# Top-16 probabilities times values: the values become the weights, on four column tiles

## The diff under test

The values of a head, widened to 32 columns (16 values, the rest ones), become the weights, and the turned probabilities move. Two heads times two chunks stand on four column tiles of 32. So the sums run once for two slots, between the two runs of transposes of every second slot. The result stands turned in FO: every four slots ScalarE copies it to f_kept, TensorE transposes it back into R as a new use (f_back0 to f_back3), and VectorE divides from there and empties R. f_pt has four places and not two. The uses f_o, f_out and f_vals move by one to three slots, as do their readers.

```diff
...
-R_USES = (("q1", 0), ("spread3", -1), ("k1", 0), ("f_k1", -2), ("v1", 0), ("f_o", -3), ("a_out", -1),
-          ("q2", 0), ("spread0", 0), ("k2", 0), ("f_out", -3), ("v2", 0), ("turn_f", -1),
-          ("q3", 0), ("spread1", 0), ("k3", 0), ("f_q0", -1), ("v3", 0), ("turn_a", 1), ("f_k0", -1),
-          ("q0", 1), ("spread2", 0), ("k0", 1), ("v0", 1), ("f_vals", -1), ("f_q1", -1))
+R_USES = (("q1", 0), ("spread3", -1), ("k1", 0), ("f_k1", -2), ("v1", 0), ("f_back3", -3), ("a_out", -1),
+          ("q2", 0), ("spread0", 0), ("k2", 0), ("f_o", -3), ("v2", 0), ("f_back0", -2), ("turn_f", -1), ("f_out", -3),
+          ("q3", 0), ("spread1", 0), ("k3", 0), ("f_q0", -1), ("v3", 0), ("f_back1", -2), ("turn_a", 1), ("f_k0", -1),
+          ("q0", 1), ("spread2", 0), ("k0", 1), ("v0", 1), ("f_back2", -2), ("f_q1", -1), ("f_vals", -1))
...
-        v_f = pair("v_f", [P, CH, H, HD + 1])
+        v_f = pair("v_f", [P, CH, H, 2 * HD])
...
-        f_pt = sb("f_pt", [P, 2, 2, CH, P])
+        f_pt = sb("f_pt", [P, CH, 2, CH, P])
+        f_kept = sb("f_kept", [P, 2 * P])
...
-            def f_v(s, par, i, n, e):
+            def f_v(s, par, i, n):
                 p, c = divmod(i, CH)
-                pe.wait_ge(f_t_ready, 2 * n + e + 1)
-                if c == 0 and e == 0:
-                    wait(pe, f_norm, 4 * s + p)
-                    if i == 0:
+                pe.wait_ge(f_t_ready, 2 * n + 2)
+                if c == 1:
+                    wait(pe, fo_emptied, 4 * s + p)
+                    if i == 1:
                         pe.wait_ge(r_emptied, r_use(s + 1, "f_vals"))
-                at = (2 * c + e) * (HD + 1)
                 for k in range(CH):
-                    m = pe.matmul(FO[:, at:at + HD + 1], f_pt[:, i % 2, e, k, :], v_f[par][:, k, 2 * p + e, :],
-                                  start=(c == 0 and e == 0 and k == 0), stop=(k == CH - 1), skip_group_check=True)
-                if e:
-                    m.then_inc(f_pv, 1)
+                    for u in range(4):
+                        m = pe.matmul(FO[32 * u:32 * u + 32, (c // 2) * P:(c // 2 + 1) * P], v_f[par][:, k, 2 * p + u % 2, :],
+                                      f_pt[:, c - 1 + u // 2, u % 2, k, :], start=(c == 1 and k == 0), stop=(k == CH - 1),
+                                      skip_group_check=True)
+                m.then_inc(f_pv, 1)
+            def f_back(b, s, p):
+                fill(b, f"f_back{p}")
+                pe.wait_ge(fo_emptied, 4 * s + p + 1)
+                for c in range(2):
+                    m = pe.transpose(R[:, c * P:(c + 1) * P], f_kept[:, c * P:(c + 1) * P], ident[:, :])
+                m.then_inc(r_filled, 1)
...
-                    turn_rows(b, "f_o", f_o, f_norm, 4 * (b - 2))
+                    f_back(b, b - 3, 3)
+                if t in (6, 10, 14) and there(b - 2):
+                    f_back(b, b - 2, t // CH - 1)
                 if t == 3 and there(b - 1):
                     out_a(b, b - 1, (2, 3))
                 if t == 5 and there(b - 3):
+                    turn_rows(b, "f_o", f_o, r_emptied, r_use(b, "f_back3"))
+                if t == 7 and there(b - 3):
                     out_f(b, b - 3)
...
-                if f:
-                    f_v(*f, 0)
+                if f and f[2] % 2:
+                    f_v(*f)
                 if turned:
                     turn_f(turned[2], turned[3], 1, 0)
-                if f:
-                    f_v(*f, 1)
...
-            def keep_f(i, n, e):
+            def keep_f(s, i, n, e):
                 act.wait_ge(f_turned, 2 * n + e + 1)
-                wait(act, f_pv, n - 1)
-                nc.scalar.copy(f_pt[:, i % 2, e, :, :], TB[:, :].rearrange("p (c n) -> p c n", c=CH)).then_inc(f_t_ready, 1)
+                wait(act, f_pv, n // 2 - 1 if isinstance(n, int) else SLOTS1 // 2 * s + i // 2 - 1)
+                nc.scalar.copy(f_pt[:, i % CH, e, :, :], TB[:, :].rearrange("p (c n) -> p c n", c=CH)).then_inc(f_t_ready, 1)
+            def empty_fo(b, s, p):
+                act.wait_ge(f_pv, 8 * s + 2 * p + 2)
+                before = (b, "f_back3") if p == 0 else (b, f"f_back{p - 1}") if p < 3 else (b - 1, "f_back2")
+                if r_exists(*before):
+                    act.wait_ge(r_emptied, r_use(*before))
+                nc.scalar.copy(f_kept[:, :], FO[:, 0:2 * P]).then_inc(fo_emptied, 1)
...
+                f = pair_at(b, par, t, F_SLOTS + 4)
+                if f and f[2] % CH == CH - 1:
+                    empty_fo(b, f[0], f[2] // CH)
...
-                dve.wait_ge(f_pv, CH * (4 * s + p + 1))
+                dve.wait_ge(r_filled, r_use(b, f"f_back{p}"))
                 if p == 0 and r_exists(b, "f_o"):
                     dve.wait_ge(r_emptied, r_use(b, "f_o"))
-                acc = FO[:, 0:H * (HD + 1)].rearrange("p (c e d) -> p c e d", c=CH, e=2)
+                acc = R[:, 0:2 * P].rearrange("p (c e d) -> p c e d", c=CH, e=2)
                 inv = f_inv[:, :].rearrange("p (c e) -> p c e", c=CH)
                 own.then(V.reciprocal(inv.unsqueeze(3), acc[:, :, :, HD:HD + 1]))
                 V.tensor_tensor(f_o[:, :, 2 * p * HD:(2 * p + 2) * HD].rearrange("p c (e d) -> p c e d", e=2),
                                 acc[:, :, :, 0:HD], inv.unsqueeze(3).to_broadcast([P, CH, 2, HD]), ALU.mult
-                                ).then_inc(f_norm, 1)
+                                ).then_inc(r_emptied, 1)
...
-                p = pair_at(b, par, t, F_SLOTS + 4)
-                if p and p[2] % CH == CH - 1:
-                    f_n(b, p[0], p[2] // CH)
+                if t == 3 and there(b - 3):
+                    f_n(b, b - 3, 3)
+                if t in (7, 11, 15) and there(b - 2):
+                    f_n(b, b - 2, t // CH - 1)
                 if t == 4 and there(b - 1):
                     a_h(b, par)
-                if t == 6 and there(b - 3):
+                if t == 8 and there(b - 3):
                     f_h(b, b - 3, 1 - par)
-                if t == 15 and there(b - 1):
-                    f_vals(b, b - 1, 1 - par)
+                if t == 0 and there(b - 2):
+                    f_vals(b - 1, b - 2, par)
...
```

More of the change, by code:

```diff
@@ L1179, in layer1 @@
         f_pv = sem("f_pv")
-        f_norm = sem("f_norm")
+        fo_emptied = sem("fo_emptied")
         out_stored = sem("out_stored")
@@ L1276, in one @@
                     load(b + 1, 1 - par)
-                if t == 6 and r_exists(b, "f_out"):
+                if t == 8 and r_exists(b, "f_out"):
                     wait_apart(sync, (weights_in, LOADS), (r_emptied, r_use(b, "f_out")))
@@ L1331, in one @@
                     rotate("k", b, s, j, k_swapped, k_rotated)
-                if t == 7 and there(b - 1):
+                if t == 9 and there(b - 1):
                     residual_f(b, par)
@@ L1511, in second_use @@
                     f_qk(b, b - 1, "f_k0", 2)
-                if t == 14 and there(b - 1):
+                if t == 15 and there(b - 1):
                     f_vals(b, b - 1)
@@ L1585, in second_use @@
                     empty(b, "f_k1", k_f[:, 1, :], bias=f_bqk[:, 3:4], scale=1.0)
-                if t == 2 and there(b - 3):
+                if t == 5 and there(b - 3):
                     empty(b, "f_o", f_ot[:, :])
@@ L1630, in one @@
                     if turned:
-                        keep_f(turned[2], turned[3], e)
+                        keep_f(turned[0], turned[2], turned[3], e)
                     if f:
```

## The program it belongs to

```python
x = x + (conv3(x) + pos_b)                          # per channel, along the sequence
q, k, v = split(x @ qkv_w.T + qkv_b)                # 8 heads of 16 features
logits = einsum('bmd,bpd->bmp', q * scale, k)       # 512 x 512 for each head
_, idx = top_k(logits, 16)
attn = softmax(einsum('bmd,bmkd->bmk', q * scale, k[idx]))
out = einsum('bmk,bmkd->bmd', attn, v[idx])
return merge_heads(out) @ wo_w.T + wo_b
```

## Baseline

| what | value |
|---|---|
| time, median of 3 | 8068.59 us (8060.89 to 8069.78) |
| profiled execution: time, span | 8085.46 us, 8083.7 us |
| busy over the span | PE 85%, DVE 77%, POOL 65%, ACT 47% |
| layer 1, 5850 to 6950 us: PE, DVE, ACT, POOL busy | 1051.69, 939.15, 654.81, 515.62 us |
| granted TensorE clock, 0 to 5700 us and 5850 to 6950 us | 0.72 and 0.96 |

### One profiled run, no edit

One profiled execution on the slowest core, in us unless ns is written; L12 is line 12 of the kernel. 1 busy time (PEld: TensorE's weight loads), 2 busy tenths in 40 slices (PEclk: granted clock), 3 DMA queues, 4 the chain that ended last, 5 costly groups with the idle time before them and its releaser, 6 DMA issues. The chain is left out here.

```text
span 8083.7 us, 152053 instructions
## 1 busy us (share of the span) xinstructions
PE 6841.3 (85%) x44352; PEld 5890.3 (73%) x44352; DVE 6194.3 (77%) x29017; ACT 3775.3 (47%) x10994; POOL 5222.4 (65%) x5147
## 2 busy tenths in 40 slices
PE   7878888788888888878788888855999999999999
PEld 6877777777787877777777787753666666666667
DVE  4777777777777777777777777763889888888886
ACT  3434444344444444444444443433666555565653
POOL 2777777777777777777777777774444444444443
PEclk7767777776776767777777677767999999999995
DMA  1333333333333333333333333332000000000000
GB/s 60 102 103 103 103 103 103 103 103 102 104 102 103 104 102 103 103 102 103 102 104 102 103 104 102 104 103 65 22 17 22 17 17 20 19 17 20 20 10 5
DMA packets 260996, 607.74 MB, mean 75 GB/s; under 512 B 75184, under 2 KB 110000, under 8 KB 260144
## 3 DMA queue, kind: packets, MB, share of 16 engines
q0 software_dynamic: 198656, 541.33, 22.8%
q1 hardware_dynamic: 61616, 59.07, 2.1%
HBM read 558.17 MB, written 8.39 MB: 70 GB/s over the span
## 5 line engine op out<-in xcount | busy, mean ns | idle before, releaser
L398 POOL DMA_INDIRECT rows<-experts_dram,idx_of x4096 | 4002.9, 977 | 1265.1 <-issue 1247.7
L1299 POOL TENSOR_TENSOR f_p<-f_s,f_e 128x512 f32<-128x512 f32 x512 | 639.9, 1269 | 1260.8 <-DVE f_s L1688 1066.2
L552 PE MATMUL S<-rows,weights_diag_of 128*128 128x128 f32 x6144 | 1032.7, 347 | 333.7 <-ACT weights_diag_of L712 328.3
L552 PEld LDWEIGHTS S<-rows,weights_diag_of 128*128 128x128 f32 x6144 | 1004.5, 260 | 360.1 <-ACT weights_diag_of L712 328.3
L948 DVE CUSTOM_DVE_ANT_0 rows<-rows,q_tok_of 128x128 f32<-128x128 f32 x4096 | 969.6, 286 | 367.5 <-DMA rows<-experts_dram,idx_of 366.7
L448 PEld LDWEIGHTS nr_bank<-h_t_of,w_hh 128*128 128x128 f32 x8192 | 1088.1, 213 | 213.7 <-DVE h_t_of L845 167.7
L448 PE MATMUL nr_bank<-h_t_of,w_hh 128*128 128x16 f32 x8192 | 1081.1, 275 | 137.3 <-DVE h_t_of L845 137.1
L712 ACT ACTIVATE weights_diag_of<-ident,val 128x128 f32<-128x128 f32 x3072 | 918.2, 389 | 30.3 <-DVE val L963 30.3
L448 PE MATMUL z_bank<-h_t_of,w_hh 128*128 128x16 f32 x4096 | 623.9, 286 | 0.0
L643 ACT ACTIVATE tr<-r_in 128x64 f32<-128x64 f32 x512 | 131.6, 257 | 1003.6 <-DVE r_in L826 1003.6
L448 PEld LDWEIGHTS z_bank<-h_t_of,w_hh 128*128 128x128 f32 x4096 | 589.9, 222 | 0.0
(11 more groups left out here) (215 smaller groups left out, 14036.7 us busy)
## 6 DMA issues: line engine op xcount, KB each, us to landing
rows<-experts_dram,idx_of POOLq DMA_INDIRECT x4096
swapped_q<-raw_q SPq DMA_DIRECT2D x128, 128.0 KB, 2.0
swapped_k<-raw_k SPq DMA_DIRECT2D x128, 128.0 KB, 2.0
pe_rows<-pe_dram SPq DMA_DIRECT2D x64, 64.0 KB, 1.9
hidden<-h_of SPq DMA_DIRECT2D x64, 64.0 KB, 2.1
h_a_seq<-hidden SPq DMA_DIRECT2D x16, 256.0 KB, 2.8
out<-f_out SPq DMA_DIRECT2D x16, 256.0 KB, 2.3
emb<-tok_w_dram,tile_ids POOLq DMA_INDIRECT x64, 2.5
```

The costliest lines, as they stand in the source:

```text
L398: pool.indirect_dma_start(out=rows[:, j, :], out_offset=None, in_=d["experts"], in_offset=bass.IndirectOffsetOnAxis(ap=idx[par][:, j:j + 1 ...
L552: m = pe.matmul(S[0][:, 0:P], weights_diag[g % 2][:, j, :], rows[:, g * GS + j, P:2 * P], start=(g == 0 and j == 0), stop=(g == UP_GROUPS ...
L1299: pool.tensor_tensor(f_p[:, i % 2, e, :], f_s[:, i % 2, e, :], f_e[:, i % 2, e, :], ALU.mult).then_inc(f_probs, 1)
```

## Expected

TensorE was taken to pace most of layer 1: 1.9 - 0.15 - 0.75 = 1.0 us for two slots, 88 us over 16 sequences with 5.5 pairs, less 25 us of holds, about 60 us; predicted 8,010 us, range 7,925 to 8,110.

## Measured

The edit saved 1.6% of the run time.

The changed kernel takes 7937.37 us (7931.47 to 7939.95), against 8068.75 us: ratio 0.9838, 95% interval 0.9821 to 0.9855, 131 us less.

A forecast was written before the change was run, and what follows sets the result against it.

The forecast's parts named there:

- passes of 40 ns: Layer 1's top-16 sums: likeliest time of a four-tile pass, range 28 to 64 ns; 1.3 us for two slots, 1.9 us less.
- 0.15 us of transposes back: Layer 1, TensorE: two transposes back each four slots, costing 0.15 us for two slots by half of the 0.59 us run.
- 0.75 us of new waiting for the copy: Slots without sums: nothing stands between the transposes into bank TB; its copy takes 0.587 us, 0.75 us with handoffs.
- TensorE pacing 11 of 16 slots: Layer 1: TensorE sets the pace in about 11 of 16 slots, VectorE in the other 5.
- 1.0 us by 5.5 pairs and 16 sequences: Layer 1: net saving for two slots, times the pairs paced by TensorE in all sequences, 88 us.
- the holds of the shared bank R: Layer 1: R held four more times a sequence until VectorE has read it, 0.4 us each, 25 us in all.
- the slow passes seen in the middle: Top-16 sums at the lower clock: 8 passes took 1.52 us, not 0.80 us; used in the strongest slower case.
- The clock's sign: TensorE: idler stretches would let its clock fall more often, the strongest way to slower; chance of slower 0.25.
- The feared slower case: Layer 1: more low-clock stretches together with four-tile passes of 64 ns give about 8,150 us; chance of slower 0.25.
- sixteen stretches of 10 us: Layer 1: one more lower-clock stretch in each sequence, some 10 us longer.

## Review

### Why it got faster, and why by twice the forecast

**The main cause.** TensorE sets the pace in most of layer 1, and its time in the top-16 sums fell from 3.20 us to 1.01 us for a pair of slots. With 17 moving columns and 128 columns of weights a pass took 100 ns, and 105 ns with 64 moving columns, so it was nearly all loading. With the values as 32-column weights on four column tiles in turn, a pass takes 32 ns. When the same passes ran eight in a row on one tile they took 75 ns and the kernel 8045.27 us, against 7937.37 us. When they were made three times over, 2.76 us for a pair, the time was 8067.45 us, the kernel before's within the error. So the tiles' overlap carries 108 of the 131 us.

The other 23 us are for the most part not TensorE's time in the sums. With eight passes in a row on one tile a pair costs TensorE 2.39 us, 0.75 us of waiting for the copy and 0.11 us of transposes back, 3.25 us against 3.20 us before, and the kernel was still 20 us faster than the kernel before (ratio 0.9974, 0.9962 to 0.9985). With the passes three times over a pair costs 3.62 us, and the time was the same. The traces show where the difference lies: in ten sequences of the middle the gain of 83 us falls to 5 us with the first of these kernels and turns into a loss of 13 us with the second, but of the 81 us gained behind them 50 and 47 us stay. That part goes with the granted clock of the end, 0.50 before and 0.81 in both; at the lower clock eight passes in a row on one tile also save something, 4.43 us a pair and not 6.08 us.

The Trainium skill, "TensorE: Matmul & The Clock Gate", section "Measured speedup vs the span model", gives a measured speedup of 2.38 times for three column tiles with 32 columns of weights and 512 moving ones. Here, with 128 moving columns, four tiles in turn make 75 / 32 = 2.3 times. The same page of the Trainium skill, section "Wait — 56ns, not 53.3ns?", states a floor of about 25 ns from one matmul's start to the next; the 29 ns of the 96 passes in 2.76 us stay just above it.

**What held.** The forecast was faster by about 60 us, from passes of 40 ns, 0.15 us of transposes back, 0.75 us of new waiting for the copy, and TensorE pacing 11 of 16 slots. The direction was right. So was the new wait where it was expected: 0.75 us from the last transpose to the next in the slots that lost their sums, 77 us of TensorE's idleness in 1,650 us. The way back's transposes measured 0.11 us for a pair.

**What failed: one saving for every sequence, at one clock.** The forecast multiplied 1.0 us by 5.5 pairs and 16 sequences, as if the whole of layer 1 were its middle at full clock. That makes 3.9 us for each sequence after the holds of the shared bank R. The profiled executions differ by 154 us: 83 us lie in ten sequences of the middle, 8.3 us each, and 81 us in the three sequences and the drain behind them (the start took 10 us longer). There are two gaps in it.

- The end. Once the dense attention is over, the kernel before ran at a granted clock of 0.50 for 192 us, with TensorE busy for 188 of them: one slot took 7.02 us, 3.04 us of it the sums. Nearly every slot there was TensorE's. Now 32 passes take 1.87 us even at the lower clock, against 6.08 us for a pair before; VectorE paces many of the slots, and the clock stands at 0.70. This stretch took 142 us. But the passes saved are the smaller part of these 50 us: with the passes three times over a pair's sums took 5.12 us at a clock of 0.53, so that nothing is saved once the wait for the copy is added, and still the stretch took 153 us, at 0.81. So 39 of the 50 us come without TensorE time saved in the sums, and the higher clock is what the traces show in its place. The forecast took the slow passes seen in the middle (eight in 1.52 us) only as what might go wrong, and not as the state of the whole end.
- The clock's sign. The forecast feared that a less busy TensorE would lose its clock more often. In the middle TensorE is indeed less busy, 966 us of 1,100 and not 1,052, and the granted clock rose from 0.96 to 0.98. The mean time of a sequence lay 5.4 us over the shortest before and lies 2.2 us over it now, 32 us over ten sequences; I put this down to low clock and its timing, which no run shows by itself. The clock also rose where TensorE was not made idler: with the kernel before made to move 64 columns in each pass and not 17, and nothing taken away, the time fell by 30 us (ratio 0.9961, 0.9944 to 0.9978) and the clock of the middle rose to 0.98.

The Trainium skill, "TensorE: Matmul & The Clock Gate", section "What's actually happening", ties the lower clock to a TensorE that was idle and the full one to a TensorE that was busy. In this case the lower clock did not go with more idleness in the profile: 188 us busy out of 192 went with 0.50, 118 us out of 142 with 0.70, and 131 us out of 153 with 0.81 where the passes were made three times. The measurement decides here.

**Sizes that were off.** A pass took 32 ns and not 40 ns, 0.3 us more saved for a pair. Holding the shared bank R until VectorE has read it was put at 0.4 us each, 25 us on top of the work. With the whole way back left out, its division too, the kernel took 7918.34 us, 19 us less in all with overlapping intervals, and 14 us of that are TensorE's transposes (64 times 0.22 us). The holds are still there to see: in 1,650 us of the trace TensorE waits 31.5 us for that division, 27.9 us of it at the one use of the bank that stands right behind the first transposes back of a sequence. Before, it waited 19.5 us for VectorE, at another use. So the waits grew by 12 us, and with 5 us left for them out of the 19 us little of that became time of the kernel. The forecast's 3.9 us a sequence stands beside 5.1 us in the shortest periods (146.6 to 141.5 us). A net 3.20 - 1.01 - 0.75 - 0.11 = 1.33 us for each of 5.5 pairs would be 7.3 us. Two things in the trace can make up the rest, and no run separates them: VectorE now paces more slots, busy 992 us of 1,100 with TensorE at 966 us, and TensorE waits for the copy of TB also before the transposes of the dense attention, 34.8 us in 1,650 us against 6.8 us before. The feared slower case was not added up rightly either: sixteen stretches of 10 us, 25 us of holds and a net saving of 22 us give about 8,230 us and not 8,150 us.

**What stays open.** What in the changed kernel lifts the clock at the end was not settled. With 64 columns moving in the last two sequences alone the clock there was 0.60, the end 14 us shorter in the trace, and the timed ratio 0.9981 (0.9961 to 1.0001) shows no sure gain. The changed kernel's start took 10 us longer in the profiled execution. The first of GpSimd's sums h_f, 9.7 us later there, stands anywhere from 5,668.5 to 5,696.1 us in the eight traces of the kernels in this document, so single traces differ by more than that before the middle begins.

### What to carry to other kernels

Where few columns move against wide weights, a pass can be nearly all loading: make the narrow operand the weights and let each pass go to the next column tile, and do not finish one tile before the next. Look at the granted clock stretch by stretch before pricing a saving, the drain above all: here the last 192 us ran at 0.50, eight passes took 1.52 us there and not 0.80 us, and a change of what TensorE does moved the clock itself. And when work is batched into every second slot, look for what it used to cover; here two tiles in every slot were within 11 us of four tiles in every second one.

### What the runs showed of the hardware that was not expected

- The granted clock stood at 0.50 for 192 us while the profile shows TensorE busy for 188 us of them.
- Giving TensorE more columns to move made the whole kernel faster: 8038.56 us with 64 columns against 8068.45 us with 17, though a pass went from 100 to 105 ns.
- A pass of 128 moving columns against 32 columns of weights takes 75 ns on one tile in a row, 62 ns on two in turn, 32 ns on four in turn (29 ns in a run of 96), all in the middle of layer 1; at a granted clock of 0.50 the 32 passes took 4.43 us on one tile in a row and 1.87 us on four in turn.
